# A three-part decoder layer on one core: head outputs and denominators summed straight from the exponentials, with precomputed values

## The chip, the cores and the metric

One Trainium2 chip; the kernel uses one of its cores. The metric is the device time of one execution in microseconds. Before the change the median of three runs is 1585.43 us (1584.96 to 1586.05).

## What is computed

Sixteen images of 256 tokens with 128 channels pass through three sublayers, each with a residual and a layer norm behind it:

```python
x = layernorm(x + ssm(x))
x = layernorm(x + cross_attention(x, ctx))
x = layernorm(x + experts(x))
```

- `ssm`: an in-projection to 256 channels and 256 gates, a convolution over 4 tokens, step sizes, and a scan over the tokens with 16 states per channel; the read-outs of the states are summed, gated and projected back.
- `cross_attention`: 8 heads of 128 channels. All images attend to the same 1024 keys (16 x 64 context tokens with 96 channels). A head computes

```python
sim  = 1.5 * 128**-0.5 * (x @ Wq_h) @ (ctx @ Wk_h).T   # up to a constant per query
attn = softmax(sim)
out += attn @ (ctx @ Wv_h) @ Wout_h                      # and bout once
```

- `experts`: a router with 8 sigmoids, the best two normalised to a sum of 1; each expert is 128 to 128 with a squared relu, and 128 back.

## The kernel before

The weights of a head are folded ahead of the loop: `wqk` holds Wq_h Wk_h^T (96 channels of context per head), `wvo` holds Wv_h Wout_h (96 x 128 per head, with a column for the denominator). A key is then a context token itself.

**Order of the work.** There are five hand-written programs, one per engine: SyncE issues DMAs, TensorE multiplies, ScalarE, GpSimd and VectorE do the rest. Each runs in its written order and waits on counting semaphores; no scheduler moves anything. `run_pipeline` calls `iteration(i)` for i = -3 to 17 on each engine, and calls `fold` or `low_weights` (the preparation of weights) before i = -1. An iteration has eight **slots**, h = 0 to 7, and works on several images at once: the in-projection of image i+3 (`hs`), convolution, gate and steps of i+2, the scan of i+1, the attention heads of i, x2, routing and experts of i-1, the last norm and the store of i-2. The tables `SCANS` and `DECAYS` say which states are scanned in which slot, `HIDDEN_AT` and `OUTS_AT` where the experts run.

**The attention in a slot.** Slot h works on four heads at once. With g = 8i + h - 1 (`LAG` is 1) it makes the score tiles of head g, the queries, row scores and row maxima of head g+2, and the output sums of head g-2. Heads go in pairs: a tile of scores or exponentials (`st`, `p_t`) has 128 keys and twice 256 queries. The chain of one head is:

1. `queries` (L498 to L500): three matmuls of the high and low parts into the PSUM bank `qz`, the query product; ScalarE copies it to `q_hi` (L734), VectorE takes the rest as `q_lo` (L1069).
2. `row_scores` (L430): queries on the rows, all 1024 keys in the two banks of `sm`, once for each half of the queries (qt 0 and 1); VectorE takes the row maximum `mx` of each half (L997), the first and the second maximum. TensorE transposes them to a row (L618), and ScalarE copies it into the last row of `q_hi` (L823), so that the scores come out less their maximum.
3. `scores` (L416 to L418) into `st`, exponentials by ScalarE into `p_t` (L654), four key tiles (`CH`) per slot.
4. `weigh` (L420): one f32 matmul per key tile adds the weighted context of a pair of heads into the bank `gb` (97 rows, the last one for the denominator). Tiles 2 and 3 of a slot's head are weighed in the next slot.
5. ScalarE copies `gb` to `g_t` (L758); two matmuls with `wvo` (L582) give a head's output and denominator z, again in the bank `qz`; VectorE takes the reciprocal (L1125) and adds z over the denominator to `acc` (L1132).

`acc` holds x1 + bout, written by GpSimd in slot 3 (L882), then the heads and, for the next sublayer, it is normalised to x2 (L674). The head outputs of two images meet in the one `acc`: GpSimd's start of image i waits until image i-1 has been read by the normalisation.

**The other engines' work around it.** GpSimd makes the drive `db` of a state (L863) and its read-out `hc` (L870); VectorE scans (L971), adds the read-out to `ysum` (L982), convolves (L1035, L1039), weighs the experts (L1023) and takes the moments (L1001, L1005) and the shift (`centre`, L1011) of each layer norm. ScalarE makes the decays `da` (L662), the inverse deviations `rstd` (L669) and the norms (L674). `mf` is one PSUM bank that many products share in the order of `USES`.

The two places that the change turns on:

```python
m = mm(gb[0:CD + 1, :], ctx_1[:, kt, :], p_t[:, kt, :, :]..., start=kt == 0, stop=kt == KT - 1)
...
m = mm(qz[:, (H + 1) * qt:(H + 1) * qt + H + 1], g_t[:, ph % 2, 128 * qt:128 * qt + 128],
       wvo[:, ph, :], start=True, stop=True)
```

## Time and profile before

| | |
|---|---|
| median of three runs | 1585.43 us (1584.96 to 1586.05) |
| profiled execution, its own time | 1584.36 us |
| its span in the profile | 1582.6 us |
| granted TensorE clock, mean of the core | 0.947 |
| TensorE busy (matmuls) | 1351.5 us, 85% |
| VectorE busy | 1330.4 us, 84% |
| ScalarE busy | 932.9 us, 59% |
| GpSimd busy | 866.0 us, 55% |
| instructions | 19664 |

The shares are means over a start without attention, some fourteen iterations in which everything runs at once, and an end without scans. Between two starts of the same VectorE instruction of neighbouring images the middle part repeats every 92 us or so, and what is read from one image holds for the others. A group's "idle before" is the time its engine stood still just ahead of it, with the engine and line that ended it.

### The profile page before, as it was taken

How to read it: one execution, taken by the hardware profiler on the slowest of the kernel's cores; microseconds unless marked ns; L12 is line 12 of the kernel's file. 1: busy time of each engine (PE TensorE's matmuls, PEld its weight loads, DVE VectorE, ACT ScalarE, POOL GpSimd, SP SyncE). 2: the span in 40 equal slices, each digit the busy share in tenths (PEclk: the TensorE clock that was granted, in tenths of full speed). 3: DMA queues.
4: the chain of work that ended last, by engine and by line, in shares of the span. 5: the costliest groups of instructions: out<-in, count | busy, mean ns of one | idle time of the engine just before them, and what ended most of it. 6: DMA issues, size and time to landing. Idle time of an engine off the chain costs nothing.

```text
span 1582.6 us, 19664 instructions
## 1 busy us (share of the span) xinstructions
PE 1351.5 (85%) x5696; PEld 876.9 (55%) x5696; DVE 1330.4 (84%) x2308; ACT 932.9 (59%) x2074; POOL 866.0 (55%) x621
## 2 busy tenths in 40 slices
PE   4148989999898988989898998989899898999996
PEld 3025656555565656556565655646565564656664
DVE  4988898988889898888989888898988889787443
ACT  4446656656566665665666566566656656654443
POOL 3777665655566465556646655664655666463000
PEclk9558999999999999999999999999999999999998
DMA  7031202030210203021120302111030201200000
GB/s 232 4 114 35 80 12 100 4 111 8 81 37 22 93 4 111 7 81 37 36 79 4 111 7 81 37 39 76 4 111 7 81 34 41 75 4 1 4 1 7
DMA packets 33931, 79.75 MB, mean 50 GB/s; under 512 B 4864, under 2 KB 16448, under 8 KB 33824
## 3 DMA queue, kind: packets, MB, share of 16 engines
q1 hardware_dynamic: 33376, 78.29, 14.7%
q8 instruction: 47, 0.77, 0.2%
q14 instruction: 60, 0.49, 0.1%
q10 hardware_dynamic: 448, 0.20, 0.1%
HBM read 75.86 MB, written 2.62 MB: 50 GB/s over the span
## 4 chain that ended last, share of the span: by engine, by line
PE 40%; DVE 32%; issue 15%; ACT 5%; POOL 1%; DVEq 0%; ACTq 0%; POOLq 0%
PE gb L426 13%; DVE hst L971 11%; PE sm L438 5%; DVE ysum L982 5%; DVE mx L997 4%; PE st L416 3%; PE st L417 3%; PE st L418 3%; PE mf L455 3%; DVE acc L1132 2%; DVE vz L1035 2%; PE qz L582 2%; ACT da L662 2%; DVE acc L1023 1%; ACT x L674 1%
## 5 line engine op out<-in xcount | busy, mean ns | idle before, releaser
L870 POOL TENSOR_TENSOR hc<-hst,c_all 128x512 f32<-128x512 f32 x248 | 324.8, 1310 | 453.1 <-DVE hst L971 453.1
L426 PE MATMUL gb<-p_t,ctx 128*97 128x512 f32 x1024 | 538.2, 607 | 0.1
L971 DVE TENSOR_TENSOR_SCAN hst<-da,db 128x512 f32<-128x512 f32 x256 | 392.3, 1533 | 26.0 <-issue 21.7
L863 POOL TENSOR_TENSOR db<-dtu,b_all 128x512 f32<-128x512 f32 x256 | 391.6, 1533 | 1.3
L997 DVE TENSOR_REDUCE mx<-sm 128x1 fp32r<-128x1024 f32 x256 | 311.3, 1216 | 77.3 <-PE sm L438 77.3
L654 ACT ACTIVATE p_t<-st 128x512 f32<-128x512 f32 x512 | 302.0, 590 | 71.2 <-PE st L418 67.6
L416 PE MATMUL st<-q_hi,key_hi 97*128 97x512 f32 x512 | 321.4, 628 | 0.6 <-issue 0.6
L662 ACT ACTIVATE da<-dt,a_neg 128x255 f32<-128x255 f32 x512 | 229.0, 498 | 23.0 <-POOL dt L905 22.7
L438 PE MATMUL sm<-key_hi,q_hi 96*128 96x512 f32 x512 | 180.1, 434 | 51.2 <-DVE mx L997 45.2
L417 PE MATMUL st<-q_lo,key_hi 97*128 97x512 f32 x512 | 204.6, 400 | 0.0
L418 PE MATMUL st<-q_hi,key_lo 97*128 97x512 f32 x512 | 202.8, 396 | 0.0
L426 PEld LDWEIGHTS gb<-p_t,ctx 128*97 128x97 f32 x1024 | 156.4, 168 | 39.2 <-issue 6.2
L982 DVE TENSOR_TENSOR ysum<-ysum,hc 128x512 f32<-128x512 f32 x256 | 172.3, 673 | 0.1
L823 ACT ACTIVATE q_hi<-sm 1x256 fp32r<-1x256 f32 x128 | 48.1, 376 | 184.4 <-PE sm L618 184.1
L416 PEld LDWEIGHTS st<-q_hi,key_hi 97*128 97x128 f32 x512 | 98.3, 192 | 94.6 <-issue 52.3
L438 PEld LDWEIGHTS sm<-key_hi,q_hi 96*128 96x128 f32 x512 | 87.4, 197 | 106.8 <-issue 86.9
L417 PEld LDWEIGHTS st<-q_lo,key_hi 97*128 97x128 f32 x512 | 99.0, 193 | 56.6 <-issue 51.7
L734 ACT ACTIVATE q_hi<-qz 96x256 fp32r<-96x256 f32 x128 | 48.6, 380 | 112.3 <-PE qz L500 111.9
L582 PEld LDWEIGHTS qz<-wvo,g_t 97*128 97x128 f32 x512 | 78.1, 195 | 62.6 <-issue 60.8
L418 PEld LDWEIGHTS st<-q_hi,key_lo 97*128 97x128 f32 x512 | 97.4, 190 | 21.7
L681 ACT ACTIVATE relu<-mf 128x512 f32<-128x512 f32 x60 | 35.9, 598 | 97.9 <-PE mf L447 97.9
L498 PE MATMUL qz<-x_hi,wqk_hi 128*96 128x256 f32 x128 | 60.6, 473 | 34.1 <-DVE acc L1132 33.2
(156 smaller groups left out, 1932.0 us busy)
## 6 DMA issues: line engine op xcount, KB each, us to landing
b_all<-bc_rows SPq DMA_DIRECT2D x64, 512.0 KB, 6.4
c_all<-bc_rows SPq DMA_DIRECT2D x64, 512.0 KB, 7.4
x_t<-in_x_t SPq DMA_DIRECT2D x16, 128.0 KB, 2.0
x_tok<-in_x SPq DMA_DIRECT2D x16, 128.0 KB, 2.1
out<-out_tok SPq DMA_DIRECT2D x16, 128.0 KB, 4.7
w<-in_w SPq DMA_DIRECT2D x2, 512.0 KB, 6.6
p_t<-in_wq_t SPq DMA_DIRECT2D x1, 512.0 KB, 6.3
p_t<-in_wo SPq DMA_DIRECT2D x1, 512.0 KB, 7.7
```

The source lines that it names most:

```text
L416: mm(st[c % 2][:, :], key_hi[:, ks], hi, start=True, stop=False)
L417: mm(st[c % 2][:, :], key_hi[:, ks], lo, start=False, stop=False)
L418: mm(st[c % 2][:, :], key_lo[:, ks], hi, start=False, stop=True).then_inc(st_full, 1)
L426: m = mm(gb[0:CD + 1, :], ctx_1[:, kt, :], p_t[:, kt, :, :].rearrange("p a q -> p (a q)"), start=kt == 0, stop=kt == KT - 1)
L438: m = mm(sm[:, 512 * k:512 * k + 512], q_hi[0:CD, (h // 2) % 2, h % 2, 128 * qt:128 * qt + 128], key_hi[0:CD, 512 * k:512 * k + 512], star ...
L654: fn(p_t[:, CH * (h % 2) + c, :, :], st[c % 2][:, :].rearrange("p (a q) -> p a q", a=2), ACT.Exp).then_inc(p_ready, 1)
L662: m = fn(da[:, n % RING, ct, 1:L], dt[:, ct, 1:L], ACT.Exp, scale=a_neg[:, ct, n:n + 1])
L863: tt(db[:, n % RING], dtu[:, :, :], b_all[:, n:n + 1, :].to_broadcast([128, CT, L]), ALU.mult).then_inc(db_ready, 1)
L870: tt(hc[:, n % RING], hst[:, n % RING], c_all[:, n:n + 1, :].to_broadcast([128, CT, L]), ALU.mult).then_inc(hc_ready, 1)
L971: v.tensor_tensor_scan(rows, decays, drives, 0.0, ALU.mult, ALU.add).then_inc(scan_done, 1)
L982: v.tensor_tensor(ysum[:, :, :], ysum[:, :, :], hc[:, n % RING], ALU.add).then_inc(ysum_done, 1)
L997: v.tensor_reduce(mx[:, qt, CD:CD + 1], sm[:, :], AX.X, ALU.max).then_inc(max_ready, 1)
```

## The change

- **Values.** `values` (128 keys x 8 key tiles x 8 heads x 129) holds each key's contribution to each head's output, Wv_h Wout_h applied to the context, with a column of ones for the denominator. In iteration -1, one key tile per slot, `fold_values` makes it with two matmuls of 512 columns into the `st` banks and `copy_values` copies them with ScalarE; 16 matmuls and 16 copies in all.
- **Weighing.** `weigh` now does four matmuls per key tile, one for each head of the pair and each half of the queries: 128 keys x 128 queries of `p_t` as weights, 129 columns of `values` streamed, summed over the eight key tiles in two banks `z0`, `z1`. These hold head outputs and denominators directly. The bank `gb`, the copy `g_t`, the matmuls of L582 and the load of `ctx` with tokens on the partitions are gone. The first tile of a pair is weighed behind the transposes of its slot and no longer ahead of them.
- **Query product.** It is written to the bank of the row scores, `sm`, when the row of maxima before it has been read (`row_ready`); the first row scores wait until VectorE has taken `q_lo` from there.
- **Sums.** VectorE adds the two heads of a pair together, at odd slots, between the first scan's read-out and the second maximum, and no longer one head per slot at its end. `acc` has two copies (image i uses i % 2), and GpSimd starts one in slot 1.
- **Norm of the attention.** The moments of x2 come first in slot 2, their `rstd` ahead of the row copy of that slot, the shift at the end of slot 2, and the normalisation behind the first exponential of slot 3, ahead of `q_hi`.
- **Places in memory.** `w1` is loaded by ScalarE's queue within the fold, into the space of `p_t`; several tiles share memory with others (`ctx_t` with `acc`, `wvo` with the experts' layers, `wqk` with `y`).

The diff, cut to this (declarations of shared tiles, waits of the preparation and renumbered uses are left out):

```diff
-        gb = psum("gb", [128, 512])
-        qz = psum("qz", [128, 512])
+        z_bank = [psum(f"z{a}", [128, 512]) for a in range(2)]
+        z = [bank[:, 0:QT * (H + 1)].rearrange("p (q c) -> p q c", q=QT) for bank in z_bank]
...
+        acc = ctx_then_acc[:, 0:2 * QT * H].rearrange("p (b q c) -> p b q c", b=2, q=QT)
...
-        ctx_1 = sb("ctx_1", [128, KT, CD + 1])
...
+        values = sb("values", [128, KT, HEADS, H + 1])
...
-        g_t = sb("g_t", [CD + 1, 2, L])
...
-        acc = sb("acc", [128, QT, H])
+        w1 = unfolded[:, 0:E * W]
+        rden = sb("rden", [128, 2, QT])
...
-            (w1[:, :], d["w1"]), (w2[:, :, :], d["w2"]),
...
+            def fold_values(kt):
+                for f in range(2):
+                    if kt:
+                        pe.wait_ge(values_set, 2 * kt - 1 + f)
+                    mm(st[f][:, :], ctx_t[:, 128 * kt:128 * kt + 128], wvo[:, 4 * f:4 * f + 4, :].rearrange("p h c -> p (h c)"),
+                       start=True, stop=True).then_inc(values_full, 1)
...
-                if isinstance(g, int) and g == 0 and c == 0:
+                if g == 0 and c == 0:
                     pe.wait_ge(key_lo_set, 1)
+                    pe.wait_ge(values_set, 2 * KT)
...
-            def weigh(g, h, c, pairs):
+            def weigh(g, h, c):
+
                 kt = CH * (h % 2) + c
                 pe.wait_ge(p_ready, CH * g + c + 1)
-                if kt == 0:
-                    if due(pairs):
-                        pe.wait_ge(g_t_ready, pairs)
-                m = mm(gb[0:CD + 1, :], ctx_1[:, kt, :], p_t[:, kt, :, :].rearrange("p a q -> p (a q)"), start=kt == 0, stop=kt == KT - 1)
-                if kt == KT - 1:
-                    m.then_inc(g_full, 1)
+                for a in range(2):
+                    if kt == 0 and due(past := g - 1 + a):
+                        pe.wait_ge(acc_added, past)
+                    for qt in range(QT):
+                        m = mm(z[a][:, qt, :], p_t[:, kt, a, 128 * qt:128 * qt + 128], values[:, kt, h - h % 2 + a, :],
+                               start=kt == 0 and qt == 0, stop=kt == KT - 1 and qt == QT - 1)
+                    if kt == KT - 1:
+                        m.then_inc(z_full, 1)
...
             def row_scores(g, h, qt):
-                pe.wait_ge(q_hi_ready, g + 1)
+
                 if qt == 0:
-                    if due(past := g):
-                        pe.wait_ge(row_ready, past)
+                    pe.wait_ge(q_lo_ready, g + 1)
                 else:
                     pe.wait_ge(max_ready, QT * g + qt)
...
-                if due(past := g - 2):
-                    pe.wait_ge(acc_added, past)
-                mm(qz[0:CD, 0:L], wqk_hi[:, nh, :], x1_hi[:, :], start=True, stop=False)
-                mm(qz[0:CD, 0:L], wqk_hi[:, nh, :], x1_lo[:, :], start=False, stop=False)
-                mm(qz[0:CD, 0:L], wqk_lo[:, nh, :], x1_hi[:, :], start=False, stop=True).then_inc(q_full, 1)
+                if due(past := g + 2):
+                    pe.wait_ge(row_ready, past)
+                mm(sm[0:CD, 0:L], wqk_hi[:, nh, :], x1_hi[:, :], start=True, stop=False)
+                mm(sm[0:CD, 0:L], wqk_hi[:, nh, :], x1_lo[:, :], start=False, stop=False)
+                mm(sm[0:CD, 0:L], wqk_lo[:, nh, :], x1_hi[:, :], start=False, stop=True).then_inc(q_full, 1)
...
-                    if valid_head(g):
-                        weigh(g, hd, 0, pairs)
+                    if valid_head(g) and hd % 2:
+                        weigh(g, hd, 0)
                     if valid(js) and h == 6:
...
-                    if valid_head(g - 2):
-
-                        ph = (hd - 2) % HEADS
-                        pe.wait_ge(g_t_ready, pairs)
-                        if valid_head(g + 2):
-                            pe.wait_ge(q_lo_ready, g + 3)
-                        else:
-                            pe.wait_ge(acc_added, g - 2)
-                        for qt in range(QT):
-                            m = mm(qz[:, (H + 1) * qt:(H + 1) * qt + H + 1], g_t[:, ph % 2, 128 * qt:128 * qt + 128],
-                                   wvo[:, ph, :], start=True, stop=True)
-                        m.then_inc(z_full, 1)
-
...
                     if valid_head(g):
-                        weigh(g, hd, 1, pairs)
+                        if hd % 2 == 0:
+                            weigh(g, hd, 0)
+                        weigh(g, hd, 1)
+                    if i == -1:
+                        fold_values(h)
...
+                act.dma_start(w1, d["w1"]).then_inc(w1_loaded, 16)
...
+                act.wait_ge(w1_loaded, 16)
+                fn(w1_hi[:, :], w1, ACT.Copy).then_inc(w1_hi_set, 1)
+
+            def copy_values(kt):
+                for f in range(2):
+                    act.wait_ge(values_full, 2 * kt + f + 1)
+                    fn(values[:, kt, 4 * f:4 * f + 4, 0:H], st[f][:, :].rearrange("p (h c) -> p h c", h=4), ACT.Copy) \
+                        .then_inc(values_set, 1)

...
+                    if valid(jx) and h == 3:
+                        normalise(1, jx, x2, acc[:, jx % 2])
...
-                        fn(q_hi[0:CD, (nh // 2) % 2, nh % 2, :], qz[0:CD, 0:L], ACT.Copy).then_inc(q_hi_ready, 1)
+                        fn(q_hi[0:CD, (nh // 2) % 2, nh % 2, :], sm[0:CD, 0:L], ACT.Copy).then_inc(q_hi_ready, 1)
...
-                    if valid_head(g - 1) and hd % 2 == 0:
-                        act.wait_ge(g_full, pairs)
-                        fn(g_t[:, :, :], gb[0:CD + 1, :].rearrange("p (a q) -> p a q", a=2), ACT.Copy).then_inc(g_t_ready, 1)
...
-                    if valid(jx) and h == 3:
-                        normalise(1, jx, x2, acc)
...
+                    if valid(jx) and h == 2:
+                        inverse_std(1, jx)
...
-                    if valid(jx) and h == 2:
-                        inverse_std(1, jx)
...
-                    if valid(i) and h == 3:
+                    if valid(i) and h == 1:

                         pool.wait_ge(normed[0], QT * (i + 1))
-                        if due(past := QT * i):
+                        if due(past := QT * (i - 1)):
                             pool.wait_ge(normed[1], past)
-                        tt(acc[:, :, :], x1[:, :, :], bout[:, :, :], ALU.add).then_inc(acc_started, 1)
+                        if i == 0:
+                            pool.wait_ge(values_full, 2 * KT)
+                            pool.wait_ge(key_lo_set, 1)
+                        tt(acc[:, i % 2], x1[:, :, :], bout[:, :, :], ALU.add).then_inc(acc_started, 1)
...
-                    if valid(jx) and h == 3:
-                        centre(1, jx)
+                    if valid(jx) and h == 2:
+                        dve.wait_ge(acc_added, HEADS * (jx + 1))
+                        moments(1, jx, acc[:, jx % 2])
...
+                    if valid_head(g - 2) and hd % 2 == 0:
+
+                        for a in range(2):
+                            dve.wait_ge(z_full, g - 1 + a)
+                            v.reciprocal(rden[:, a, :], z[a][:, :, H]).then_inc(rden_ready, 1)
+                        owner = jx if h == 1 else i
+                        for a in range(2):
+                            dve.wait_ge(rden_ready, g - 1 + a)
+                            if h == 3 and a == 0:
+                                dve.wait_ge(acc_started, i + 1)
+                            else:
+                                dve.wait_ge(acc_added, g - 2 + a)
+                            for qt in range(QT):
+                                m = v.scalar_tensor_tensor(acc[:, owner % 2, qt, :], z[a][:, qt, 0:H], rden[:, a, qt:qt + 1],
+                                                           acc[:, owner % 2, qt, :], ALU.mult, ALU.add)
+                            m.then_inc(acc_added, 1)
...
-                    if valid_head(g - 2):
-
-                        dve.wait_ge(z_full, g - 1)
-                        z = qz[:, 0:QT * (H + 1)].rearrange("p (q c) -> p q c", q=QT)
-                        v.reciprocal(rden[:, :], z[:, :, H]).then_inc(rden_ready, 1)
-                        dve.wait_ge(rden_ready, g - 1)
-                        if h == 3:
-                            dve.wait_ge(acc_started, i + 1)
-                        else:
-                            dve.wait_ge(acc_added, g - 2)
-                        for qt in range(QT):
-                            m = v.scalar_tensor_tensor(acc[:, qt, :], z[:, qt, 0:H], rden[:, qt:qt + 1], acc[:, qt, :], ALU.mult, ALU.add)
-                        m.then_inc(acc_added, 1)
-                    if valid(jx) and h == 2:
-                        dve.wait_ge(acc_added, g - 1)
-                        moments(1, jx, acc)
...
+                    if valid(jx) and h == 2:
+                        centre(1, jx)
```

The order on TensorE around the query product, settled iterations. Names: `x_hi` and `x_lo` are the parts of x1, `st` a score bank, `sm` the two banks of the row scores. Before:

```order
L498 MATMUL qz<-x_hi,wqk_hi 96x256 [waits acc_added]
L499 MATMUL qz<-x_lo,wqk_hi 96x256
L500 MATMUL qz<-x_hi,wqk_lo 96x256
L416 MATMUL st<-q_hi,key_hi 128x512 [waits p_ready]
L417 MATMUL st<-q_lo,key_hi 128x512
L418 MATMUL st<-q_hi,key_lo 128x512
L438 MATMUL sm<-key_hi,q_hi 128x512 [waits row_ready,q_hi_ready]
L438 MATMUL sm<-key_hi,q_hi 128x512
```

Now:

```order
L507 MATMUL sm<-x_hi,wqk_hi 96x256 [waits row_ready]
L508 MATMUL sm<-x_lo,wqk_hi 96x256
L509 MATMUL sm<-x_hi,wqk_lo 96x256
L424 MATMUL st<-q_hi,key_hi 128x512 [waits p_ready]
L425 MATMUL st<-q_lo,key_hi 128x512
L426 MATMUL st<-q_hi,key_lo 128x512
L448 MATMUL sm<-key_hi,q_hi 128x512 [waits q_lo_ready]
L448 MATMUL sm<-key_hi,q_hi 128x512
```

The product has changed its bank and its wait, and the first row scores wait for `q_lo` and no longer for `q_hi` alone; the score tile between them stays.

The order on VectorE in slot 1. `hst` is a scan, `mx` a row maximum, `rden` a reciprocal of denominators. Before:

```order
L1069 TENSOR_TENSOR q_lo<-qz,q_hi 96x256 [waits q_hi_ready]
L997 TENSOR_REDUCE mx<-sm 128x1 [waits row_full,sm_full]
L971 SCALAR_TENSOR_TENSOR hst<-da,db 128x512 [waits hc_ready,db_ready,da_ready]
L982 TENSOR_TENSOR ysum<-ysum,hc 128x512 [waits ysum_done,hc_ready]
L997 TENSOR_REDUCE mx<-sm 128x1 [waits row_full,sm_full]
L971 SCALAR_TENSOR_TENSOR hst<-da,db 128x512 [waits hc_ready,db_ready,da_ready]
L982 TENSOR_TENSOR ysum<-ysum,hc 128x512 [waits ysum_done,hc_ready]
L1125 RECIPROCAL rden<-qz 128x2 [waits z_full]
L1132 SCALAR_TENSOR_TENSOR acc<-qz,rden,acc 128x128 [waits acc_added,rden_ready]
L1132 SCALAR_TENSOR_TENSOR acc<-qz,rden,acc 128x128
```

Now (`ctx_then_acc` is `acc`):

```order
L1075 TENSOR_TENSOR q_lo<-sm,q_hi 96x256 [waits q_hi_ready]
L1003 TENSOR_REDUCE mx<-sm 128x1 [waits row_full,sm_full]
L977 SCALAR_TENSOR_TENSOR hst<-da,db 128x512 [waits hc_ready,db_ready,da_ready]
L988 TENSOR_TENSOR ysum<-ysum,hc 128x512 [waits ysum_done,hc_ready]
L1110 RECIPROCAL rden<-z 128x2 [waits z_full] x2
L1119 SCALAR_TENSOR_TENSOR ctx_then_acc<-z,rden,ctx_then_acc 128x128 [waits acc_added,rden_ready]
L1119 SCALAR_TENSOR_TENSOR ctx_then_acc<-z,rden,ctx_then_acc 128x128
L1119 SCALAR_TENSOR_TENSOR ctx_then_acc<-z,rden,ctx_then_acc 128x128 [waits acc_added,rden_ready]
L1119 SCALAR_TENSOR_TENSOR ctx_then_acc<-z,rden,ctx_then_acc 128x128
L1003 TENSOR_REDUCE mx<-sm 128x1 [waits row_full,sm_full]
```

The sums of a head stood behind the third read-out; those of a pair now stand between the second read-out and the second maximum.

The order on ScalarE where slot 3 begins. Before, the first exponential of the slot, and what follows it up to the normalisation of x2:

```order
L654 ACTIVATE p_t<-st 128x512 [waits st_full]
L734 ACTIVATE q_hi<-qz 96x256 [waits q_full]
L662 ACTIVATE da<-dt,a_neg 128x255 [waits scan_done,dt_ready]
L662 ACTIVATE da<-dt,a_neg 128x255
L654 ACTIVATE p_t<-st 128x512 [waits st_full]
L758 ACTIVATE g_t<-gb 97x512 [waits g_full]
L662 ACTIVATE da<-dt,a_neg 128x255 [waits scan_done,dt_ready]
L662 ACTIVATE da<-dt,a_neg 128x255
L791 ACTIVATE rms<-mf 96x256 [waits mf_full]
L793 ACTIVATE rms<-rms 96x256 [waits mf_drained]
L674 ACTIVATE x<-acc,shift,rstd 128x128 [waits shift_ready1]
L674 ACTIVATE x<-acc,shift,rstd 128x128
```

Now:

```order
L663 ACTIVATE p_t<-st 128x512 [waits st_full]
L683 ACTIVATE x<-ctx_then_acc,shift,rstd 128x128 [waits shift_ready1]
L683 ACTIVATE x<-ctx_then_acc,shift,rstd 128x128
L744 ACTIVATE q_hi<-sm 96x256 [waits q_full]
```

The normalisation (the two rows onto `x`) stood behind the decays, the copy of `gb` and `rms`; now it stands ahead of `q_hi`.

## Rows read from the trace of the kernel before

**Rows 1.** Busy times of one settled image: us, engines (count), PEclk, DMA share, GB/s.
```profile
653.63:745.77 92.14, 82.27 (x356) 53.43 (x355) 81.81 (x145) 57.58 (x129) 54.38 (x40) 0.98 0.16 51
```

**Rows 2.** Waits of VectorE in that image: us in total, times, longest.
```profile
DVE mx L997 <- PE sm L438: 4.1, 6, 1.4
...
DVE rden L1125 <- PE qz L582: 1.7, 1, 1.7
...
DVE hst L971 <- issue: 1.6, 1, 1.6
```

**Rows 3.** Timeline of VectorE: start, us, line, operation, tiles, [idle before <-releaser].
```profile
709.62 0.41 DVE L1069 TENSOR_TENSOR q_lo<-qz,q_hi 96x256 fp32r<-96x256 f32 x1
...
735.84 1.22 DVE L997 TENSOR_REDUCE mx<-sm 128x1 fp32r<-128x1024 f32 x1 [0.89 <-PE sm L438]
...
756.84 2.05 DVE L971 TENSOR_TENSOR_SCAN hst<-da,db 128x512 f32<-128x512 f32 x1
...
759.39 0.15 DVE L1125 RECIPROCAL rden<-qz 128x2 f32<-128x2 f32 x1
...
760.10 1.25 DVE L1023 SCALAR_TENSOR_TENSOR acc<-mf,top_w,acc 128x128 f32<-128x128 f32 x4
...
761.97 0.41 DVE L1069 TENSOR_TENSOR q_lo<-qz,q_hi 96x256 fp32r<-96x256 f32 x1
...
762.97 1.19 DVE L997 TENSOR_REDUCE mx<-sm 128x1 fp32r<-128x1024 f32 x1
```

**Rows 4.** Timeline of TensorE, end of slot 1 and start of slot 2.
```profile
757.65 0.31 PE L618 MATMUL sm<-ident_r,mx 128*97 128x128 f32 x2
...
759.38 1.02 PE L426 MATMUL gb<-p_t,ctx 128*97 128x512 f32 x2
...
760.24 0.36 PE L498 MATMUL qz<-x_hi,wqk_hi 128*96 128x256 f32 x1
```

**Rows 5.** TensorE at the outputs of slot 4, and the source view of L455.
```profile
703.12 0.61 PE L582 MATMUL qz<-wvo,g_t 97*128 97x129 f32 x4
...
703.56 1.06 PE L455 MATMUL mf<-w,hid 128*128 128x128 f32 x8
...
704.38 0.48 PE L416 MATMUL st<-q_hi,key_hi 97*128 97x512 f32 x1
...
L455 PEld LDWEIGHTS mf<-w,hid x488: 186/192/338, 244.5 to 1574.2; 128*128 128x128 f32 x163
```

**Rows 6.** Source views of L971 and L1035 (ns min/median/max), lines view of L971.
```profile
L971 DVE TENSOR_TENSOR_SCAN hst<-da,db x256: 1193/1228/2331, 31.8 to 1448.2; 128x512 f32<-128x512 f32 x128
...
L971 DVE TENSOR_TENSOR_SCAN hst<-da,db 128x512 f32<-128x512 f32 x256 | 392.3, 1533 | 26.0 <-issue 21.7 <-POOL db L863 4.1
...
L1035 DVE TENSOR_SCALAR vz<-hs,chan x32: 407/1164/1880, 7.5 to 1299.7; 128x256 f32<-128x256 f32 x32
```

**Rows 7.** Timeline of TensorE, row scores of slots 7 and 2.
```profile
735.10 0.70 PE L438 MATMUL sm<-key_hi,q_hi 96*128 96x512 f32 x2
...
764.31 0.70 PE L438 MATMUL sm<-key_hi,q_hi 96*128 96x512 f32 x2 [0.72 <-DVE mx L997]
```

**Rows 8.** Timeline of ScalarE, queries of slots 5 and 2, normalisation of slot 3.
```profile
708.32 0.38 ACT L734 ACTIVATE q_hi<-qz 96x256 fp32r<-96x256 f32 x1 [0.61 <-PE qz L500]
...
760.87 0.38 ACT L734 ACTIVATE q_hi<-qz 96x256 fp32r<-96x256 f32 x1 [0.70 <-PE qz L500]
...
777.17 0.86 ACT L674 ACTIVATE x<-acc,shift,rstd 128x128 f32<-128x128 f32 x2
```

**Rows 9.** DMA issues: tile, queue, count, KB each, us from issue to landing.
```profile
p_t<-in_wq_t SPq DMA_DIRECT2D x1, 512.0 KB, 6.3
```

**Rows 10.** Timeline of TensorE after two waits, in slots 3 and 4.
```profile
685.95 0.44 PE L553 MATMUL mf<-ident,x 128*128 128x128 f32 x2 [1.42 <-ACT x L674]
...
699.58 1.19 PE L438 MATMUL sm<-key_hi,q_hi 96*128 96x512 f32 x2 [2.56 <-DVE mx L997]
```

**Rows 11.** Busy times of the stretch behind the second of them.
```profile
699.00:702.00 3.00, 2.42 (x9) 2.26 (x10) 1.62 (x2) 0.00 (x0) 0.00 (x0) 0.54 1.02 392
```

75 lines of the change are left out of this document (33 added, 42 removed).

## The prediction

> **What bounds the kernel now.** I read the busy times by image first, then the waits of VectorE, then the timelines of TensorE, ScalarE and VectorE side by side. In the settled stretch one image takes 92.14 us; TensorE is busy for 82.27 and VectorE for 81.81 of it [rows 1]. Neither engine is full. They hand each other results in a fixed order, and what counts is how long VectorE, which has the less slack, stands still. Three of its stops matter here [rows 2]: 4.1 us before row maxima, waiting for the row scores; 1.7 us in slot 4, waiting for the head outputs; and 1.6 us before a scan ("issue"). That scan waits for a drive on GpSimd, whose queue is held by the start of `acc`: that write waits until the last reader of the single `acc` has finished. Of the 4.1 us, 1.4 (the longest) and 0.89 [rows 3] stand before second maxima, so 1.8 before first ones.
>
> **TensorE's side of the change.** A score tile was weighed by one f32 matmul of 512 columns in two records; from its start to the next start takes 0.86 us (759.38 to 760.24) [rows 4]. Now it is four matmuls of 129 columns in eight records. The nearest row is the expert output, 128 x 128 weights and 128 columns: eight records run from 703.56 to 704.38, 0.82 us [rows 5]; 129 columns make that 0.83, and the old head outputs, four records in 0.44 us, make it 0.88 [rows 5]. So weighing costs the same, and I put its change at nothing. What goes is the head-output pair: 8 x 0.44 = 3.5 us per image. It gains nothing by itself, since TensorE is idle for some 10 us per image already; it only shortens what VectorE waits for. ScalarE's copy of the weighted context also goes; ScalarE is busy 57.58 us of the 92 [rows 1], so that is worth nothing either.
>
> The rule against this part is in the Trainium skill, "TensorE: Matmul & The Clock Gate", section "LDWEIGHTS (loading the stationary operand)": a weight load costs by its columns. Each 129-column record now brings a load of 128 columns, where 512 columns shared one of 97. If the loads stood in line with the matmuls the weighing would about double; the sum would be that of the third rival below; the rows on the expert outputs say that they do not.
>
> **VectorE: what goes.** The wait in slot 4 falls from 1.7 to some 0.3 us, since routing now comes first and only the expert outputs are waited for: -1.4. The stalled scan goes, because `acc` has two copies and is started in slot 1, where GpSimd stands waiting for a scan anyway: -1.6. In slot 7 the sums of a head pair lie between the two maxima and cover the 0.89: -0.9. The work is the same: two sums with their reciprocals, about 0.71 us per head (759.39 to 760.10) [rows 3], now done as pairs.
>
> The fourth gain is contention. A scan takes 1193 ns at best, 2331 at worst, and 1228 in the median [rows 6]; the scan at 756.84 took 2.05 us [rows 3], while GpSimd worked on the next drive. A pair of sums (1.4 us), which reads PSUM, now stands between first and second scan in slots 1 and 3, and lets GpSimd finish: two times about 0.9 us. Convolution, routing compare and the last scan of slot 2 meet GpSimd less often, by an estimate of 1.7 us. Together -3.5; the bounds are 0 (every meeting only moves) and 9 (16 scans of 305 ns excess, by the mean 1533 against 1228, are 4.9; the two first convolution steps, 1164 ns in the median against 407 at best, are 1.5 [rows 6]; the later steps and the routing compares I put at 2.5, in the same proportion). I take a value below the middle, since slots 3 and 7 keep two scans that are close together.
>
> **VectorE: what comes.** The query product moves into the bank of the row scores. A first row score may now start only when `q_lo` has been taken from that bank, and the first maximum is the next instruction on VectorE in six of eight slots (slots 2 and 4 have other work there). So VectorE waits for the whole trip: TensorE starts 0.15 us after it is released (762.97 + 1.19 to 764.31) [rows 3, 7], two matmuls take 0.70 (735.10 to 735.80), and VectorE starts 0.04 later [rows 3, 7]. With 0.08 us that consecutive instructions otherwise overlap, this is 0.97 us, six times 5.8, less the 1.8 already paid: **+4.0**. Behind the waiting row scores, on TensorE, stand a weighing, a score tile and the second row scores; they come late by as much, but the first maximum and what VectorE does behind it are longer than they are, so that nobody waits for them again. The row-ready wait that the query product takes on costs nothing: the row is read right after the transposes, two weighings before the product.
>
> Then the way from the second maximum to the next `q_lo`. From the transposes to `q_hi` it is 760.87 - 757.65 = 3.2 us [rows 4, 8], plus 0.15 before, 0.38 for `q_hi` and 0.05: 3.8. After slots 1, 3, 5 and 7 one more weighing stands in it (the first of the next pair, moved behind the transposes): 4.7. VectorE used to arrive later than that; now it arrives earlier, as its sums have moved ahead of the second maximum. Slot 1: from the scan to the next `q_lo` 761.97 - 756.84 = 5.1, less 0.71 for the sum and 0.85 for contention, is 3.6, so it waits 1.1. Slots 5 and 7, counted alike: 0.3 and 0.6. Slot 4: VectorE was at `q_lo` at 709.62, `q_hi` was done at 708.70 [rows 3, 8]; VectorE is earlier by 0.71 + 1.4, so it waits 1.2. Slot 2: the shift is now its last instruction there, and ScalarE, in order, does the normalisation (0.86) and `q_hi` (0.38) only after it [rows 8]: 1.3. Together **+4.5**. In slot 6 the sum that covered the wait for rstd0 is gone: +0.5.
>
> **Sum.** Gains 1.4 + 1.6 + 0.9 + 3.5 = 7.4, losses 4.0 + 4.5 + 0.5 = 9.0: +1.6 us per image, 14 settled images, +22 us. Before them: SyncE's queue loses two loads (`ctx` and `w1`), which frees nobody; the load of `w1` is issued by ScalarE in the middle of the fold and waited for there; such a load lands in 6.3 us [rows 9], and some 2 us of that reaches the scans (0 to 4.4, with ScalarE's other work in between). The sixteen value matmuls fall mostly into TensorE's long waits; the two of slot 7 stand before the first queries, at half clock twice 1.7 us. I take 4 (bounds 0 and 10). So +6. At the end, eight heads without the scans save at most 3.5; -2, since their chain has the longer trip as well. Total +26: the profiled execution, 1584.36 us, becomes 1610. It lies 1.1 us below the median of the three runs, which changes nothing at this precision.
>
> **Rivals.**
> - *Contention falls most of the way* (faster). VectorE's new stops leave GpSimd time to run ahead, so that scans, convolution and compare nearly all start with GpSimd idle. It decides from 5.1 us of relief per image on. At 7 of the possible 9 an image is 1.9 us shorter: -27 + 4 gives about 1561. For it: the losses are themselves pauses in which GpSimd can drain. Against: each scan's end releases a read-out on GpSimd, so the next meeting is made by the scans themselves. The Trainium skill, "SBUF — State Buffer", section "SBUF: two separate sides", describes the port that VectorE and GpSimd share as a lock held for a whole instruction; the 2331 ns scan agrees with that.
> - *The clock falls more often* (slower still). After 2.56 us without a matmul the row scores of slot 4 ran in a stretch at 0.54 of full clock, most of 3 us at 1.2 GHz [rows 10, 11]; the image as a whole stands at 0.98, so nearly all the rest ran at 2.4 GHz [rows 1]. That stretch lost 3 x 0.46 = 1.4 us. TensorE will now wait about 2.4 us for the second maximum in slots 1 and 5, and if the clock falls there, the chain that VectorE waits for is longer by 1.4 each: +2.8 x 14 = 39, about 1649. Against: the transposes that had waited 1.42 us took 0.44 [rows 10].
> - *The weighing does not keep its rate*: if a record took what its weight load lasts (0.192 us [rows 5] against 0.86 / 8 = 0.107), TensorE would have 20 us more per image and be the bound, beyond 1700. I give it 2%, because of the expert-output rows.
> - *It cancels out*: gains and losses meet within 3 us.
>
> **Chances.** Forecast 0.40 (own range 1592 to 1632), clock 0.12, weighing rate 0.02, together 0.54 slower by over 0.2%; contention 0.38, faster; 0.08 within 0.2%, about what a measurement of this kernel can tell from no change. Cases of both signs matter, so the range runs from 1550 (all but the far end of the contention case) to 1650 (both falls of the clock).
>
> **What would show it.** Right: a VectorE wait of about 0.9 us before most first maxima, with TensorE as the releaser; waits before `q_lo` in slots 0, 2, 3 and 5; no scan stalled by `acc`; TensorE busy some 3.5 us less per image; an image of 93 to 95 us. Wrong: images under 91 us with a mean scan near 1.25 us (contention), or several stretches per image at half clock. A weighing call of over 1 us would refute the rate that I take from the expert outputs.

## The result, and the profile after

The changed kernel takes 1670.93 us (median of four runs, 1664.85 to 1686.59) where the kernel before takes 1585.74 (1584.96 to 1589.07, four runs): 1.0548 times as long, 95% interval 1.0471 to 1.0625. The profiled execution has a span of 1665.2 us against 1582.6. The forecast was slower by 26 us with a range up to 1650; it is slower by 85. One run of e1 (1643.79 us) and one of e2 (1912.07 us, mean granted clock 0.667) fell in a slower state and are left out of the ratios, and as the run of e2 is the one with a trace, no waits of e2 are read below.

The head of the profile after, with busy times and the granted clock in 40 slices:

```profile
span 1665.2 us, 24400 instructions
...
PE 1387.4 (83%) x8288; PEld 1162.6 (70%) x8288; DVE 1303.3 (78%) x2306; ACT 910.4 (55%) x2026; POOL 852.7 (51%) x621
...
PEclk9658988989999999999999999999999998998998
```

VectorE is busy for 27 us less than before and the span is 83 longer, so VectorE stands still for some 110 us more. Where it does is in the waits of VectorE over the whole execution (us in total, times, longest). Before:

```profile
DVE mx L997 <- PE sm L438: 77.3, 104, 1.6
DVE rden L1125 <- PE qz L582: 41.3, 19, 5.9
...
DVE q_lo L1069 <- ACT q_hi L734: 26.6, 13, 3.7
DVE hst L971 <- issue: 21.7, 14, 1.9
```

After (L1075 takes `q_lo`, L1003 is the row maximum, L1110 the reciprocal, L1017 the shift; the stop of a scan by "issue" is gone):

```profile
DVE q_lo L1075 <- ACT q_hi L744: 140.7, 98, 6.3
DVE mx L1003 <- PE sm L448: 109.5, 121, 1.6
...
DVE rden L1110 <- PE z L436: 14.0, 4, 10.2
DVE shift L1017 <- ACT rstd L678: 9.3, 19, 0.5
```

The waits before `q_lo` grow by 114 us, those before maxima by 32; head outputs give 27 back, stalled scans 22, and work 27. With 7 more before shifts (2.0 before) that is +77 of the +83. The loss has one main place: **VectorE waits for the queries.**

A settled image of the kernel after, in the view of busy times (as [rows 1]; below it two stretches in it, and one of a late image) and in the waits of VectorE (as [rows 2]):

```profile
600.13:695.76 95.63, 82.49 (x514) 69.80 (x514) 80.37 (x144) 55.72 (x125) 53.54 (x40) 0.96 0.15 49
629.00:633.00 4.00, 3.78 (x15) 3.32 (x16) 3.19 (x6) 2.84 (x8) 1.56 (x2) 0.65 0.00 0
660.00:664.00 4.00, 4.00 (x22) 3.71 (x21) 3.96 (x9) 0.97 (x2) 2.31 (x2) 0.61 0.09 38
1454.00:1458.00 4.00, 4.00 (x18) 3.90 (x18) 3.45 (x4) 1.74 (x4) 3.49 (x3) 0.50 0.00 0
```

```profile
DVE mx L1003 <- PE sm L448: 6.2, 7, 1.0
DVE q_lo L1075 <- ACT q_hi L744: 5.3, 6, 1.9
DVE x_lo L1067 <- ACT x_hi L741: 1.8, 1, 1.8
DVE shift L1017 <- ACT rstd L678: 0.5, 1, 0.5
```

An image takes 95.63 us, 3.5 more than before [rows 1]. The granted clock falls from 2.4 to 1.2 GHz twice in it (0.65 and 0.61 of full in the two stretches of 4 us), not once [rows 11]. But 3.5 us in ten such images are only 35 of the 83. I added up the idle times before `q_lo` and before the maxima in the timeline of VectorE, image by image (an image runs from one `q_lo` of slot 7 to the next):

| image | us before | us after | `q_lo` waits before | after | maxima before | after |
|---|---|---|---|---|---|---|
| 0 | 80.6 | 93.7 | 2.3 | 10.2 | 5.4 | 10.5 |
| 1 | 89.6 | 98.1 | 0.9 | 10.8 | 4.1 | 7.2 |
| 2 | 90.8 | 97.6 | 0 | 8.2 | 4.0 | 6.9 |
| 3 to 12, each | 90.8 to 93.7 | 95.6 to 95.8 | 0 | 5.3 to 5.4 | 3.7 to 4.7 | 6.2 to 6.3 |
| 13 | 93.4 | 99.0 | 0 | 9.7 | 4.7 | 6.8 |
| 14 | 85.8 | 97.9 | 4.4 | 19.7 | 5.5 | 6.9 |

Images 0, 1, 2, 13 and 14 are longer by 46 us together; these I had taken for settled ones. In images 0 and 14 a part of VectorE's other work is missing (routing and experts of an image before the first, the convolution of one behind the last), so that it comes to `q_lo` earlier and waits longer. In all five the clock is below full for longer: read microsecond by microsecond, for 43 us of image 0, 19 of image 1, 15 of image 2, 18 of image 13 and 28 of image 14, against 8 to 10 in a settled one (in the kernel before 25, 8, 4, 8 and 4 in these five). In images 1, 2 and 13 it falls in slot 1 too, where it doesn't in a settled image, and in slot 3 for longer (7 to 10 us, not some 4); `q_lo` waits behind both. Image 13, the stretches in slots 1 and 3, and the `q_lo` behind each, which waits 0.40 and 0.29 us in a settled image:

```profile
1377.00:1381.00 4.00, 4.00 (x21) 3.71 (x20) 3.47 (x7) 1.23 (x3) 2.50 (x2) 0.59 0.00 0
1401.50:1408.50 7.00, 6.11 (x26) 5.83 (x27) 5.38 (x6) 2.44 (x6) 5.84 (x5) 0.51 0.13 44
...
1382.52 0.42 DVE L1075 TENSOR_TENSOR q_lo<-sm,q_hi 96x256 fp32r<-96x256 f32 x1 [2.02 <-ACT q_hi L744]
...
1409.86 0.42 DVE L1075 TENSOR_TENSOR q_lo<-sm,q_hi 96x256 fp32r<-96x256 f32 x1 [2.98 <-ACT q_hi L744]
```

One of the long waits is that from slot 7 to slot 0 where image 14 begins, first on TensorE, then on VectorE:

```profile
1453.36 0.58 PE L613 MATMUL sm<-ident_r,mx 128*97 128x128 f32 x2 [1.13 <-DVE mx L1003]
1453.74 3.75 PE L436 MATMUL z<-values,p_t 128*128 128x129 f32 x16
1457.14 0.78 PE L424 MATMUL st<-q_hi,key_hi 97*128 97x512 f32 x1
...
1459.89 0.36 PE L507 MATMUL sm<-x_hi,wqk_hi 128*96 128x256 f32 x1
```

```profile
1456.79 0.67 DVE L988 TENSOR_TENSOR ysum<-ysum,hc 128x512 f32<-128x512 f32 x1
1460.94 0.42 DVE L1075 TENSOR_TENSOR q_lo<-sm,q_hi 96x256 fp32r<-96x256 f32 x1 [3.49 <-ACT q_hi L744]
```

Behind the transposes stand two weighings, a score tile and a third weighing before the query product; at 1.2 GHz (0.50 in the row of 1454 above) the two weighings alone last from 1453.74 to 1457.14. From transposes to query product it is 6.5 us, and VectorE has nothing left to do in 3.49 of them.

### The profile page after: what moved, and what is told of

Same layout as the page of the kernel before. It is cut to its first block, busy times and chain, and to the rows that moved or that the text cites. A ratio compares the mean times of both kernels' runs of the same rounds, so it can differ in the third digit from the quotient of the medians.

```text
span 1665.2 us, 24400 instructions
## 1 busy us (share of the span) xinstructions
PE 1387.4 (83%) x8288; PEld 1162.6 (70%) x8288; DVE 1303.3 (78%) x2306; ACT 910.4 (55%) x2026; POOL 852.7 (51%) x621
## 4 chain that ended last, share of the span: by engine, by line
PE 48%; DVE 21%; issue 15%; ACT 6%; POOL 4%; DVEq 0%; POOLq 0%; ACTq 0%
PE z L436 19%; DVE mx L1003 6%; PE sm L448 6%; DVE hst L977 5%; PE st L424 4%; PE st L425 4%; PE st L426 4%; DVE ysum L988 3%; DVE ctx_then_acc L1119 2%; PE mf L465 2%; POOL db L870 2%; PE sm L613 2%; DVE q_lo L1075 1%; ACT x L683 1%; ACT q_hi L744 1%
## 5 line engine op out<-in xcount | busy, mean ns | idle before, releaser
L436 PE MATMUL z<-values,p_t 128*128 128x129 f32 x4096 | 579.4, 291 | 0.0
L436 PEld LDWEIGHTS z<-values,p_t 128*128 128x128 f32 x4096 | 555.9, 205 | 25.0
L1003 DVE TENSOR_REDUCE mx<-sm 128x1 fp32r<-128x1024 f32 x256 | 311.5, 1217 | 109.7 <-PE sm L448 109.5
L977 DVE TENSOR_TENSOR_SCAN hst<-da,db 128x512 f32<-128x512 f32 x256 | 375.4, 1467 | 5.0 <-POOL db L870 4.1
L424 PE MATMUL st<-q_hi,key_hi 97*128 97x512 f32 x512 | 253.6, 495 | 1.1 <-ACT q_hi L830 1.1
L425 PE MATMUL st<-q_lo,key_hi 97*128 97x512 f32 x512 | 210.1, 410 | 0.0
L426 PE MATMUL st<-q_hi,key_lo 97*128 97x512 f32 x512 | 209.2, 409 | 0.0
L1075 DVE TENSOR_TENSOR q_lo<-sm,q_hi 96x256 fp32r<-96x256 f32 x128 | 53.5, 418 | 140.7 <-ACT q_hi L744 140.7
L613 PEld LDWEIGHTS sm<-ident_r,mx 128*97 128x97 f32 x256 | 38.4, 172 | 117.8 <-DVE mx L1003 110.6
L613 PE MATMUL sm<-ident_r,mx 128*97 128x128 f32 x256 | 47.1, 268 | 81.0 <-DVE mx L1003 80.8
L744 ACT ACTIVATE q_hi<-sm 96x256 fp32r<-96x256 f32 x128 | 48.4, 379 | 87.9 <-PE sm L509 87.7
```

Of the source, the lines that this page charges most:

```text
L424: mm(st[c % 2][:, :], key_hi[:, ks], hi, start=True, stop=False)
L425: mm(st[c % 2][:, :], key_hi[:, ks], lo, start=False, stop=False)
L426: mm(st[c % 2][:, :], key_lo[:, ks], hi, start=False, stop=True).then_inc(st_full, 1)
L436: m = mm(z[a][:, qt, :], p_t[:, kt, a, 128 * qt:128 * qt + 128], values[:, kt, h - h % 2 + a, :], start=kt == 0 and qt == 0, stop=kt == KT ...
L977: v.tensor_tensor_scan(rows, decays, drives, 0.0, ALU.mult, ALU.add).then_inc(scan_done, 1)
L1003: v.tensor_reduce(mx[:, qt, CD:CD + 1], sm[:, :], AX.X, ALU.max).then_inc(max_ready, 1)
```

## The experiments

Each kernel was timed in three rounds beside the kernel before; ratios are to that. "Needless matmuls" are products of constant keys into a score bank that the next score tile overwrites; they only keep TensorE busy.

### The bank, the normalisation and the clock

**e1_own_bank.** The query product in its own bank. To make room, the kernel leaves out the column of the denominators (128 columns, not 129), so that both heads' outputs lie in one bank, and the reciprocal reads an output column instead; its outputs are not those of the layer. The rest is as changed (cut, as all diffs here):

```diff
-        z = [bank[:, 0:QT * (H + 1)].rearrange("p (q c) -> p q c", q=QT) for bank in z_bank]
...
+        qz = z_bank[1]
+        z = [z_bank[0][:, QT * H * a:QT * H * a + QT * H].rearrange("p (q c) -> p q c", q=QT) for a in range(2)]
...
-                    pe.wait_ge(q_lo_ready, g + 1)
+                    pe.wait_ge(q_hi_ready, g + 1)
...
-                mm(sm[0:CD, 0:L], wqk_hi[:, nh, :], x1_hi[:, :], start=True, stop=False)
...
+                mm(qz[0:CD, 0:L], wqk_hi[:, nh, :], x1_hi[:, :], start=True, stop=False)
```

> The changed kernel with the query product in a bank of its own; the denominators are left out (128 columns instead of 129), so that both heads' outputs fit one bank. Theory (the shared bank costs the trips from q_lo over the row scores to the first maximum, 6.2 us of VectorE waits per settled image): these waits fall to some 1 to 2 us, an image to about 91 us, the whole to about 1605 (1590 to 1620). Rival (the denser weighing is what costs): nothing of that, above 1650.

Measured: 1615.96 us (median of three runs), 1.0195 (1.0162 to 1.0229). The bank is worth about what was expected, but only in part by the waits that I named. Over the whole execution:

```profile
DVE q_lo L1078 <- ACT q_hi L747: 116.6, 88, 5.0
DVE mx L1006 <- PE sm L451: 79.5, 105, 1.6
```

Maxima wait 30 us less and are back where they were before the change; the waits before `q_lo` lose 24 and still come to 117. That part isn't the bank's. Nor is all of the gain the trip: images 5 to 13 take 92.2 us and have no fall of the clock at all, while images 2 to 4 have two and take 95.6.

```profile
664.03:756.19 92.16, 78.99 (x516) 67.18 (x515) 80.46 (x145) 55.47 (x127) 54.61 (x40) 1.00 0.15 51
```

**b1_shared_bank.** The other way round, the kernel before with only the bank shared:

```diff
-                pe.wait_ge(q_hi_ready, g + 1)
...
+                    pe.wait_ge(q_lo_ready, g + 1)
...
-                mm(qz[0:CD, 0:L], wqk_hi[:, nh, :], x1_hi[:, :], start=True, stop=False)
...
+                mm(sm[0:CD, 0:L], wqk_hi[:, nh, :], x1_hi[:, :], start=True, stop=False)
```

> The kernel before with only the query product moved into the bank of the row scores. Theory: the first maxima wait for the trip in all slots but 2 and 4, +4.0 us per image, the whole 1640 (1625 to 1660). Rival (what VectorE loses there it saves at later waits): under 1600.

Measured: 1641.85 us, 1.0345 (1.0316 to 1.0374), as expected. Waits before maxima go from 77.3 to 127.9 us, those before `q_lo` only from 26.6 to 29.2:

```profile
DVE mx L993 <- PE sm L436: 127.9, 146, 2.0
...
DVE q_lo L1065 <- ACT q_hi L730: 29.2, 13, 3.7
```

So the shared bank makes the maxima late, and something else makes `q_lo` late.

**e2_norm_later.** The normalisation of x2 moved behind `q_hi` on ScalarE in slot 3:

```diff
-                    if valid(jx) and h == 3:
-                        normalise(1, jx, x2, acc[:, jx % 2])
...
                     if valid_head(g + 2):
                         act.wait_ge(q_full, g + 3)
                         fn(q_hi[0:CD, (nh // 2) % 2, nh % 2, :], sm[0:CD, 0:L], ACT.Copy).then_inc(q_hi_ready, 1)
+                    if valid(jx) and h == 3:
+                        normalise(1, jx, x2, acc[:, jx % 2])
```

> The changed kernel with the normalisation of x2 behind q_hi in slot 3. Theory: the wait before q_lo in slot 3 (1.2 us) falls to about 0.3, the fall of the clock behind it goes, an image is about 0.9 us shorter, the whole about 1659 (1650 to 1664). Rival (the later x2 makes routing and experts late by as much): 1668 to 1676.

Measured: ratio 1.0354 (1.0302 to 1.0405), some 1642 us. That is faster than the theory's range: the gain of about 28 us is more than twice what the wait in slot 3 alone would give. Why is seen in part in e5.

**e3_clock.** Six needless matmuls before the row scores of slot 3 and before the transposes of slot 5 (the two calls of `warm` are cut):

```diff
+            def warm(g, c, n):
+                pe.wait_ge(p_ready, CH * g + c - 1)
+                for _ in range(n):
+                    mm(st[c % 2][:, :], key_hi[0:CD, 0:128], key_hi[0:CD, 0:512], start=True, stop=True)
```

> The changed kernel with six matmuls of 512 columns that compute nothing needed, in two waits of TensorE, in slots 3 and 5, so that it isn't idle for 1.9 us there. Theory: both falls of the clock in a settled image go; the one in slot 5 costs VectorE its 1.9 us before q_lo in slot 6, so an image is about 1.5 us shorter and the whole about 1651 (1645 to 1656); the one in slot 3 costs nothing. Rival (the falls are a mere sign of the waits): 1666 to 1674.

Measured: 1652.42 us, 1.0419 (1.0403 to 1.0435). The number is the expected one, but not for the expected reason: a settled image still takes 95.7 us. The fall of slot 5 is gone, and another has come in slot 1, where there was none. Most of the gain lies in the first three images and the last two (image 14 is 93.5 us long, not 97.9).

**e4_clock_more.** The same with needless matmuls in slot 1 too, and at the start of the first image. Against e3, cut:

```diff
-                    if valid_head(g) and h == 5:
+                    if valid_head(g) and h in (1, 5):
                         warm(g + 1, 0, 6)
```

> The changed kernel with six needless matmuls in slots 1, 3 and 5, and five or six at the start of the first image. Theory (a fall that is prevented in slots 3 and 5 comes back in slot 1, as the trace with dummies in 3 and 5 shows; without any fall the image is as long as its own waits make it): no fall in settled images, 94.0 us per image, the whole about 1630 (1620 to 1640). Rival (falls only take up time that would be waited anyway): images stay at 95.6 and the whole at 1645 to 1655.

Measured: 1642.62 us, 1.0358 (1.034 to 1.0375): between the two theories. Images without a fall take the 94.0 us that were expected,

```profile
812.00:906.00 94.00, 83.67 (x533) 70.39 (x533) 80.57 (x143) 55.68 (x125) 53.55 (x40) 1.00 0.15 50
```

but falls remain in others, which take up to 95.9. Read microsecond by microsecond, the clock is below full in 41 stretches of the changed kernel, in 20 of the kernel before and in 19 here. So falls cost the changed kernel some 28 us at least by the medians (1671 to 1643), about 1.6 in an image that has one in slot 5.

**e5_norm_clock.** Later normalisation, and needless matmuls in slots 1 and 5 (both edits are above).

> The changed kernel with the normalisation of x2 behind q_hi in slot 3, and six needless matmuls in slots 1 and 5. Theory: the wait before q_lo in slot 3 falls from 1.2 to some 0.3 us, and there is no fall of the clock in a settled image: 93.1 us per image, the whole about 1622 (1612 to 1632). Rival (the later x2 costs what the earlier q_hi gives): as with the needless matmuls alone, above 1632.

Measured: 1621.49 us, 1.0219 (1.02 to 1.0238), as expected; settled images take 92.7 to 93.3. That is 21 us less than e4, and the waits before `q_lo` are 94.7 us in all. Between images at full clock the later normalisation gives 1.4 us (92.69 here, 94.05 in e4), so 19 in fourteen; what e2 gained beyond that may be falls of the clock, which no trace shows.

**e6_own_norm_clock.** e5 with the own bank of e1, again without the denominators.

> The changed kernel with the query product in a bank of its own (denominators left out, 128 columns), the normalisation of x2 behind q_hi in slot 3, and six needless matmuls in slots 1 and 5. Theory (shared bank, early normalisation and falls of the clock are all that the change costs, and the three prices add up): the kernel with the last two undone stands at 1621; less 4.0 us in 14 images it is 1565 (1553 to 1580), about 89.5 us per image. Rival (the waits behind one another hide: what the own bank gives is lost before q_lo): 1590 to 1610.

Measured: 1600.13 us, 1.0089 (1.0072 to 1.0106): the rival's number. The theory that these three are the whole price, and add up, falls. The own bank gives 21 us here, not 56:

```profile
DVE q_lo L1085 <- ACT q_hi L752: 106.8, 83, 5.0
DVE mx L1013 <- PE sm L451: 74.3, 92, 1.6
```

The maxima stand as in the best kernel below (74.6). Before `q_lo` the two differ by 79 us, 107 against 28, more than the 60 between their times; waits for head outputs (14.8 us, 30.1 there) and work (1303.7, 1321.1) take some of it back.

### The chain on TensorE

**e8_rows_first.** The changed kernel, shared bank and all, with another order on TensorE in slots 0 to 6:

```diff
+                    if valid_head(g + 2) and h < HEADS - 1:
+                        queries(i, g, h, nh)
                     if valid_head(g - 1):
                         weigh(g - 1, (hd - 1) % HEADS, 2)
                     if valid_head(g + 2) and h < HEADS - 1:
-                        queries(i, g, h, nh)
+                        row_scores(g + 2, nh, 0)
...
                     if valid_head(g):
                         scores(g, hd, 1)
...
-                    if valid_head(g + 2) and h < HEADS - 1:
-                        row_scores(g + 2, nh, 0)
```

> The changed kernel with the query product ahead of the third weighing, and the first row scores right behind that weighing, ahead of the second score tile (slots 0 to 6). Theory (VectorE's waits before q_lo and before the first maximum are one chain on TensorE: transposes, two or three weighings, score tiles, query product, row scores; q_lo and maximum come earlier by what is taken out of it): 0.8 us of a weighing before q_lo and 0.7 us of a score tile before the first maximum, in some five slots, so 4 to 6 us per image and 1600 (1585 to 1620). Rival (the price is the trip through the bank itself, whatever TensorE does in between): above 1650.

Measured: 1634.78 us, 1.0307 (1.0292 to 1.0322), between the two. The waits say why:

```profile
DVE mx L1003 <- PE sm L448: 127.4, 140, 2.8
DVE q_lo L1075 <- ACT q_hi L744: 56.9, 43, 6.4
```

The 84 us that went before `q_lo` (5.3 to 1.5 in a settled image) show that most of this wait is TensorE's order: the third weighing stood ahead of the query product. Falls of the clock went with it, 23 stretches against 41, and are in the 84. But the maxima take 18 of them back, since the trip through the shared bank stays; others lie in work (1318.7 us busy against 1303.3) and in waits for outputs (23.3 us before reciprocals against 14.0). Both theories hold a part.

**e9_rows_norm.** The same with the later normalisation of e2.

> The same, and the normalisation of x2 behind q_hi in slot 3. Theory: the two prices of slot 3 are the same wait in part, so a little less than the 25 to 30 us that the later normalisation gave alone: 1585 (1570 to 1605). Rival (no gain on top of the first): as the kernel with the rows first alone, within 5 us.

Measured: 1606.75 us, 1.0127 (1.011 to 1.0144), a little slower than the range; 28 us on top of e8, as alone.

### The two copies of `acc`, and the kernel before

**b2_two_acc.** The kernel before with two copies of `acc`, started in slot 1:

```diff
-                    if valid(i) and h == 3:
+                    if valid(i) and h == 1:
                         pool.wait_ge(normed[0], QT * (i + 1))
-                        if due(past := QT * i):
+                        if due(past := QT * (i - 1)):
                             pool.wait_ge(normed[1], past)
-                        tt(acc[:, :, :], x1[:, :, :], bout[:, :, :], ALU.add).then_inc(acc_started, 1)
+                        tt(acc[:, i % 2], x1[:, :, :], bout[:, :, :], ALU.add).then_inc(acc_started, 1)
```

> The kernel before with two copies of acc, each started in slot 1. Theory: the stop of 1.6 us before a scan goes, 14 images, so 1563 (1555 to 1572). Rival (GpSimd's drive then meets VectorE's scans elsewhere): 1575 to 1586.

Measured: **1539.72 us, 0.9706 (0.9688 to 0.9724)**, faster than both kernels, and twice the gain that was expected.

```profile
900.00:988.68 88.68, 80.72 (x355) 52.41 (x354) 80.98 (x144) 57.54 (x130) 53.62 (x40) 1.00 0.16 53
```

An image takes 88.7 us. The 1.6 us stop is gone, as expected; with it went the long wait of TensorE in slot 4 and the fall of the clock behind it [rows 10, 11]: the image is at full clock throughout. VectorE waits 0.8 us for head outputs, not 1.7, and works for 0.8 us less [rows 1, 2]. From `q_lo` to `q_lo`, slot 3 to 4 and slot 4 to 5 are 1.8 and 2.2 us shorter.

**b3_clock.** The kernel before with eight needless matmuls (`warm(g, 3, 8)`) ahead of the second row scores of slot 4.

> The kernel before with eight needless matmuls in the wait of TensorE before the second row scores of slot 4. Theory: its one fall of the clock per settled image goes, some 1.0 us per image, so 1572 (1565 to 1578). Rival (it falls elsewhere instead, or costs VectorE nothing): 1580 to 1590.

Measured: 1578.66 us, 0.9955 (0.994 to 0.997), just outside the theory's range. Waits for head outputs go from 41.3 to 29.0 us, but the clock now falls elsewhere in some images, for the most part in slot 3. Images without a fall take 90.9 us, 1.3 less than before; the others of images 2 to 13 take 91.8 to 91.9.

**b5_acc_shared.** b1 and b2 together.

> The kernel before with two copies of acc, started in slot 1, and the query product in the bank of the row scores. Theory: 1540 of the two copies plus 4.0 us in 14 images and some falls of the clock: 1600 (1590 to 1612), the two edits add up. Rival (with the stall gone VectorE has room for the trip): 1545 to 1580.

Measured: 1592.72 us, 1.0039 (1.0027 to 1.0051). The two edits add up: 53 us above b2, as b1 is 56 above before.

**e7_one_acc.** The changed kernel with a single `acc`, started in slot 3.

```diff
-                    if valid(i) and h == 1:
+                    if valid(i) and h == 3:
                         pool.wait_ge(normed[0], QT * (i + 1))
-                        if due(past := QT * (i - 1)):
+                        if due(past := QT * i):
```

> The changed kernel with one acc again, started in slot 3 behind the normalisation. Theory: the start waits for the normalisation of slot 3, which the change has put some 9 us earlier, so that only part of the old stall comes back: 1680 to 1700. If the two copies give the changed kernel as much as they give the kernel before, it is 1717 (1710 to 1725). Rival (in the changed kernel they give nothing): 1665 to 1678.

Measured: 1696.93 us, 1.0695 (1.0652 to 1.0737), in the theory's range, but not for its reason: no part of the old stall comes back. In the kernel before, GpSimd waits for the normalisation at 15 of its 16 starts of `acc`; here, with a single `acc`, it does so once, ahead of the first, and no scan of images 0 to 14 waits. First before, then here:

```profile
POOL acc L882 <- ACT x L674: 101.9, 15, 52.6
...
POOL ctx_then_acc L892 <- ACT x L683: 54.9, 1, 54.9
```

So in the changed kernel the stop stays away without the second copy: the normalisation, which comes earlier, is done when GpSimd gets there. In the traces, 20.6 us apart, the waits before `q_lo` are 25 us longer (165.9 against 140.7). Images 2 to 4 take 95.5 us, about as in the changed kernel; images 5 to 13 take 98.9, with the clock below full for 16 or 17 us and 9.7 us before `q_lo`, as image 13 of the changed kernel:

```profile
482.79:578.25 95.46, 81.10 (x516) 68.56 (x515) 80.12 (x145) 55.80 (x127) 53.55 (x40) 0.98 0.15 49
875.00:973.98 98.98, 85.28 (x516) 72.80 (x515) 78.45 (x144) 55.66 (x127) 53.46 (x40) 0.93 0.14 48
```

What makes an image one kind or the other isn't shown, and so neither is that the second copy is worth anything here: the changed kernel's longest run (1686.59) is as long as the shortest of this one (1687.61).

**b6_acc_rows.** b2 with the order of e8.

> The kernel before with two copies of acc, started in slot 1, and the same order on TensorE: query product, third weighing, first row scores, second score tile. Theory: the waits before first maxima (some 3 us of an image with two copies) fall by two thirds, 2 us per image, so 1512 (1500 to 1525), the fastest so far. Rival (the query product waits for the sum of the head outputs, with which it shares a bank, and comes no earlier): 1535 to 1550.

Measured: 1556.95 us, 0.9817 (0.9802 to 0.9831), slower than b2. Both theory and rival miss: waits before maxima rise from 74.6 to 86.6 us and those before `q_lo` from 27.9 to 34.3. The order brings nothing where the clock holds: images without a fall take 88.8 us, as in b2 (88.7), with 0.6 less before maxima, 0.3 more before `q_lo` and 0.3 more before `res`, the residual of `ssm`. The others of images 2 to 13 take 89.9 to 93.0, and the clock is below full in 15 stretches, in b2 in 7. Why it falls more often is open.

## Why the prediction was wrong

The direction held, and so did the waits of a settled image; the size didn't. Against the prediction's ledger for a settled image:

| term | predicted | measured |
|---|---|---|
| wait for head outputs in slot 4 | -1.4 | -1.7 (1.7 to 0) |
| scan stalled by `acc` | -1.6 | -1.6 (1.6 to 0) |
| waits before maxima (trips, less the cover of slot 7) | +3.1 | +2.1 (4.1 to 6.2) |
| waits before `q_lo` | +4.5 | +5.3 (0 to 5.3) |
| shift of slot 6 | +0.5 | +0.5 |
| contention with GpSimd | -3.5 | -1.4 (busy 81.81 to 80.37) |
| image | +1.6 | +3.5 |

The measured terms come to +3.2; the rest is spread over small waits.

- **Failed: contention.** I took 3.5 of possible 9; 1.4 came. In the lines view of the two images scans took 1450 ns in the mean, against 1531. These 2.1 us are the whole of what the settled image is longer than forecast. The rival on contention needed 5.1.
- **Failed: the clock, as a rival put at 12%.** It fell once more per image, in slot 5, where `q_lo` of the next slot then waits 1.9 us instead of the 0.3 that I counted. In slot 1, which I had paired with it, it did not fall in a settled image, but it did in images 1, 2 and 13. e4 shows 28 us in all, where the rival had 39. The sum held none of it.
- **Failed, and the largest: "14 settled images".** The step that multiplied the settled image by 14 and gave +6 to the start and -2 to the end. Images 0, 1, 2, 13 and 14 lose 46 us where 1.6 each would be 8. The ledger itself could have said why for 25 of them: a wait before `q_lo` is the way from the second maximum less VectorE's work in between, and in images 0 and 14 that work is smaller (70 and 67 us in all, 80 in a settled image) and the way longer by the clock. I never computed it for them. In images 1, 2 and 13 (21 us) the longer way is the clock's: `q_lo` waits 2.0 to 3.1 us in slots 2 and 4 each, behind the falls of slots 1 and 3, so this part is the clock rival once more. It isn't tied to the ends: in e7 most of the images in the middle are of this kind. The start up to the first `q_lo` is 0.2 us longer, the end behind image 14 1.5.
- **Half right: the price of the bank.** The trip was sized well: the first maxima of six slots wait 0.81 to 1.03 us, where 0.97 was worked out. Put into the kernel before, the bank is 56 us, 4.0 in 14 images. In the changed kernel undoing it gives 55 or 21 (e1, e6), since the wait for `q_hi` lies behind it: in e6 the maxima wait 33 us less than in e5, and `q_lo` 12 more. In e1 `q_lo` waits less too, and 19 of the 41 stretches below full clock are gone.
- **Missed: what the two copies bring.** I counted the stop, -1.6. Alone in the kernel before the edit is worth 46 us, 3.5 in a settled image: the stop 1.6, the wait for head outputs 0.9, work 0.8, the maxima 0.1. TensorE's wait in slot 4 and the fall of the clock behind it went with the stop. In the changed kernel, though, the stop is gone with a single `acc` as well (e7): the term came out at its size, but it wasn't the two copies that earned it.
- **Didn't come: TensorE busy 3.5 us less per image.** It is busy for 82.49 us, before for 82.27 [rows 1], with the clock lower on average (0.96, 0.98). At full clock it is 78.99 in e1 and 80.72 in b2, 1.7 less.
- **Held: the weighing keeps its rate.** In slot 1 the weighing of 602.13 is followed by the query product at 602.94, 0.81 us, where 0.83 was taken from the expert outputs:

```profile
602.13 1.06 PE L436 MATMUL z<-values,p_t 128*128 128x129 f32 x8
602.94 0.36 PE L507 MATMUL sm<-x_hi,wqk_hi 128*96 128x256 f32 x1
...
L436 PEld LDWEIGHTS z<-values,p_t x4096: 187/192/338, 131.6 to 1637.6; 128*128 128x128 f32 x196
```

  A record starts every 0.10 us while its load lasts 0.192, so loads lie beside matmuls. The Trainium skill, "TensorE: Matmul & The Clock Gate", section "Step-by-step: what each phase is for", says that the next tile's weights load while this tile's matmul runs; this trace agrees.
- **Held: the preparation is small.** The first `q_lo` comes at 103.41 us, before at 103.23: making the values and loading `w1` cost nothing up to there, where I had put 6 in all. The last value products come behind it, and the next `q_lo` is 1.6 us later than before (9.84 us on, not 8.21).

What the change costs, then, is 131 us against the kernel with two copies alone (1671 to 1540). Shown are the bank (53 beside the two copies, b5), the normalisation ahead of `q_hi` (21 to 28, e2, e5, e9), falls of the clock (some 28 at least, e4), and that the waits before `q_lo` come in good part from a weighing ahead of the query product (e8). These overlap, and their sum is no measure of the whole. It stays open how the 60 us between e6 and b2 divide between the sums, which moved ahead of the second maximum and no longer cover the way to `q_lo`, and the weighing, which moved behind the transposes. To undo one of them by itself wasn't tried: a new pair may only be weighed when the sums of the old one have been taken.
